# Selective scan in a decoder kernel: B and C as per-row scalars on turned blocks, C taken from turned states by VectorE, ScalarE and GpSimd

**Profile.** One profiled execution on the slowest core, in us unless ns is written; L12 is line 12 of the kernel. 1 busy time (PEld: TensorE's weight loads), 2 busy tenths in 40 slices (PEclk: granted clock), 3 DMA queues, 4 the chain that ended last, 5 costly groups with the idle time before them and its releaser, 6 DMA issues.

```text
span 2350.5 us, 38320 instructions
## 1 busy us (share of the span) xinstructions
PE 1979.8 (84%) x13380; PEld 1440.2 (61%) x13457; DVE 1547.1 (66%) x4059; ACT 1150.5 (49%) x2563; POOL 989.3 (42%) x1470
## 2 busy tenths in 40 slices
PE   6999957899985799855588899589999999997991
PEld 4888844566642456532256577368888787774770
DVE  4866567456668455557576779578887888765333
ACT  2357637334438344327565756055565556552330
POOL 3247751112123111110033446366766767754445
PEclk9999978999995899975798999899999999998995
DMA  6124430000000300010000000411111111135543
GB/s 264 46 77 143 149 117 1 1 2 2 2 29 0 155 3 2 2 38 1 0 1 1 1 1 1 159 41 43 58 42 46 41 42 48 45 105 162 122 135 105
DMA packets 57694, 130.97 MB, mean 56 GB/s; under 512 B 6656, under 2 KB 23552, under 8 KB 55520
## 3 DMA queue, kind: packets, MB, share of 16 engines
q1 hardware_dynamic: 52656, 115.80, 14.5%
q0 software_dynamic: 4560, 12.46, 2.5%
q10 hardware_dynamic: 288, 0.26, 0.0%
HBM read 100.31 MB, written 26.08 MB: 54 GB/s over the span
## 4 chain that ended last, share of the span: by engine, by line
PE 49%; DVE 9%; ACT 6%; issue 3%; POOL 2%; DMA 1%; SPq 0%; POOLq 0%; DVEq 0%; ACTq 0%
PE ps L2716 4%; PE ps L2370 4%; PE ps L2738 3%; PE ps L2762 3%; PE ps L3168 3%; PE ps L2770 2%; PE ps L2707 2%; PE ps L2698 2%; PE ps L2699 2%; PE ps L1072 2%; PE ps L2390 2%; PE ps L2726 2%; PE ps L1112 2%; PE ps L2779 1%; PE ps L1139 1%
## 5 line engine op out<-in xcount | busy, mean ns | idle before, releaser
L3026 POOL TENSOR_TENSOR K<-K 128x512 f32<-128x512 f32 x128 | 145.1, 1134 | 146.4 <-DVE K L2823 146.3
L2422 DVE TENSOR_TENSOR_SCAN W<-W,ps 128x512 f32<-128x512 f32 x128 | 153.9, 1214 | 60.1 <-PE ps L2370 28.6
L2370 PEld LDWEIGHTS ps<-K 128*128 128x128 f32 x1024 | 135.7, 198 | 80.0 <-issue 44.3
L2287 POOL TENSOR_TENSOR W<-W,K 128x512 f32<-128x512 f32 x64 | 95.4, 1491 | 209.0 <-PE ps L2393 96.6
L1305 ACT ACTIVATE K<-ps 128x768 f32<-128x768 f32 (+1 forms) x128 | 110.5, 864 | 147.7 <-PE ps L1112 146.1
L2966 ACT ACTIVATE K<-ps,K 128x256 f32<-128x256 f32 x128 | 60.6, 474 | 213.2 <-DVE K L2807 213.2
L2370 PE MATMUL ps<-K 128*128 128x128 f32 x1024 | 142.5, 285 | 24.4 <-DVE W L2422 24.1
L237 POOL TENSOR_SCALAR Z<-Z 128x1 f32<-128x1 f32 x80 | 19.0, 237 | 318.3 <-DVE Z L232 318.3
L2818 DVE TENSOR_SCALAR K<-ps,K 128x128 f32<-128x128 f32 x384 | 130.9, 403 | 27.5 <-POOL K L3043 27.1
L1350 POOL CAST K<-K 128x8 bf16<-128x8 f32 x64 | 15.0, 234 | 288.4 <-issue 157.0
L2716 PE MATMUL ps<-K 128*128 128x256 f32 x512 | 131.8, 380 | 0.7 <-ACT K L2985 0.7
(11 more groups left out here) (527 smaller groups left out, 5770.4 us busy)
## 6 DMA issues: line engine op xcount, KB each, us to landing
W<-split_weights SPq DMA_DIRECT2D x32, 768.0 KB, 4.4
split_weights<-W SPq DMA_DIRECT2D x40, 384.0 KB, 2.6
W<-in_m SPq DMA_DIRECT2D x32, 256.0 KB, 4.5
results<-K SPq DMA_DIRECT2D x63, 128.0 KB, 2.4
W<-split_weights SPq DMA_DIRECT2D x1, 5376.0 KB, 16.9
W<-in_wproj SPq DMA_DIRECT2D x16, 256.0 KB, 3.0
W<-in_m SPq DMA_DIRECT2D x32, 128.0 KB, 5.5
W<-split_weights SPq DMA_DIRECT2D x1, 3072.0 KB, 20.5
```

The lines of the kernel that those rows point to most:

```text
L2287: return eng.e.tensor_tensor(self.y[i % 5], self.st[i % 3], self.Crow[s % 4], ALU.mult)
L2370: m = e.matmul(ps[1 + 2 * (n % 2)][:, b * 128:(b + 1) * 128], self.dtuT[h][:, i, b * 128:(b + 1) * 128], self.diag[s % 4][:, b * 128:(b + ...
L2422: e.tensor_tensor_scan(self.st[i % 3], self.a[i % 3], ps[1 + 2 * (i % 2)][:, :], 0.0, ALU.mult, ALU.add).then_inc(*sig.up("m scan"))
L3026: e.tensor_tensor(Pv, Pv, st[:, 4:6].unsqueeze(2).to_broadcast([128, 2, 256]), ALU.mult).then_inc(*sig.up("x scaled"))
```

**Starting point.**

| | before |
|---|---|
| median of 3 runs | 2356.9 us (2353.18 to 2362.48) |
| profiled execution, its own time | 2352.48 us |
| its span | 2350.5 us |
| busy over the span: PE / DVE / ACT / POOL | 84% / 66% / 49% / 42% |
| mean granted TensorE clock | 0.923 |
| the scan's items | 1174.9 to about 1477 us of the span |

**Task.**

```
xz = x @ W_in;  xp, z = split(xz)
xc = silu(conv1d(xp) + conv_b)                 # kernel size 3, per channel
dt_in, Bm, Cm = split(xc @ W_x)                # 128, 16 and 16 columns
dt = softplus(dt_in @ W_dt + b_dt);  A = -exp(A_log)
h_t = exp(dt_t * A) * h_(t-1) + dt_t * B_t * u_t      # per channel and state, u = xc
y_t = sum over the 16 states of h_t * C_t
out = ((y + xc * D) * silu(z)) @ W_out
```

**Change tried.** Scan and exponential stay as they are. `dt*u` of all four channel blocks is kept turned, so that rows are on partitions; per state (a group S of four items) each 128-row block of it is scaled by B as a per-partition scalar, two blocks by ScalarE and two by GpSimd, and TensorE turns the result back, 4 transposes for an item, in place of the matmuls with the diagonal. Once four items are scanned, TensorE turns their states (16 transposes into four PSUM banks), and the states are multiplied by C as a per-partition scalar: blocks 0 and 1 by VectorE, which adds to a sum in memory in the same instruction, and blocks 2 and 3 by ScalarE, whose results GpSimd adds to the sum. At the end of a half TensorE turns the sums back and adds the D term (SUMS). The sums by identity matmuls, the spread rows of C and their bf16 split go. The parts of the diff below stand in this order: the order of the items, the new functions, and then what TensorE, VectorE, ScalarE and GpSimd issue.

```diff
+    GATES, SUMS, BACK = ((0, range(55, 61)), (1, range(90, 96))), ((0, range(72, 80)), (1, range(133, 141))), ((0, range(80, 88)), (1, range(141, 149)))
+    BY_DVE, BY_ACT = (0, 1), (2, 3)
-        self.items = [(h, s, i) for h in range(2) for s0 in range(0, 16, 2) for i in range(4) for s in (s0, s0 + 1)]
+        self.items = [(h, s, i) for h in range(2) for s in range(16) for i in range(4)]
...
+    def product(self, t, m):
+        sig, S, i = self.sig, m // 4, m % 4
+        t.wait_ge(sig["m scaled act"], 2 * S + 2)
+        t.wait_ge(sig["m scaled pool"], 2 * S + 2)
+        t.wait_ge(sig["m scan"], m - 2)
+        for b in range(4):
+            o = t.e.transpose(self.ps[1 + m % 3][:, b * 128:(b + 1) * 128], self.scaled[S % 2][:, b, i * 128:(i + 1) * 128],
+                              self.g.ident)
+        o.then_inc(*sig.up("m bu"))
+
+    def turn_states(self, t, m):
+        sig, S, i = self.sig, m // 4, m % 4
+        t.wait_ge(sig["m scan"], m + 1)
+        t.wait_ge(sig["m kept"], self.alone)
+        t.wait_ge(sig["m taken dve"], len(self.BY_DVE) * S)
+        t.wait_ge(sig["m taken act"], len(self.BY_ACT) * S)
+        for b in range(4):
+            o = t.e.transpose(self.ps[4 + b][:, i * 128:(i + 1) * 128], self.st[m % 6][:, b * 128:(b + 1) * 128], self.g.ident)
+        o.then_inc(*sig.up("m states turned"))
+
+    def scale_at(self, n, blocks):
+        S, k = divmod(n + 5, 4)
+        if 0 <= S < 32 and k in blocks:
+            yield S, blocks.index(k)
+
+    def take_at(self, n, blocks):
+        S, k = divmod(n - 7, 4)
+        for b in blocks[2 * k:2 * k + 2] if len(blocks) > 2 else blocks[k:k + 1]:
+            if 0 <= S < 32:
+                yield S, b
...
-            if 0 <= n < self.N:
-                h, s, i = self.items[n]
-                t.wait_ge(sig["m kept"], self.number["turn", h, i] + 1)
-                t.wait_ge(sig["m diagonal"], 16 * h + s + 1)
-                t.wait_ge(sig["m scan"], n - 1)
-                for b in range(4):
-                    m = e.matmul(ps[1 + 2 * (n % 2)][:, b * 128:(b + 1) * 128],
-                                 self.dtuT[h][:, i, b * 128:(b + 1) * 128], self.diag[s % 4][:, b * 128:(b + 1) * 128],
-                                 start=True, stop=True)
-                m.then_inc(*sig.up("m bu"))
...
+            if 0 <= n + 1 < self.N:
+                self.product(t, n + 1)
+            if 5 <= n < self.N + 3 and n % 4 in (1, 2):
+                for m in (0, 1):
+                    self.turn_states(t, (n - 5) // 4 * 4 + 2 * (n % 4 - 1) + m)
...
+            for S, b in self.take_at(n, self.BY_DVE):
+                h, s = divmod(S, 16)
+                v.wait_ge(sig["m states turned"], 4 * S + 4)
+                col, acc = self.BC[h][:, b, 16 + s:17 + s], self.acc[h][:, b, :]
+                if s:
+                    m = e.scalar_tensor_tensor(acc, ps[4 + b][:, :], col, acc, ALU.mult, ALU.add)
+                else:
+                    m = e.tensor_scalar(acc, ps[4 + b][:, :], col, None, ALU.mult)
+                m.then_inc(*sig.up("m taken dve"))
...
+            for S, b in self.scale_at(n, (2, 3)):
+                h, s = divmod(S, 16)
+                a.wait_ge(sig["m bu"], 4 * S - 4)
+                e.activation(self.scaled[S % 2][:, b, :], self.dtuT[h][:, b, :], ACT.Copy,
+                             scale=self.BC[h][:, b, s:s + 1]).then_inc(*sig.up("m scaled act"))
+            for S, b in self.take_at(n, self.BY_ACT):
+                a.wait_ge(sig["m states turned"], 4 * S + 4)
+...
+                    a.wait_ge(sig["m added"], k - 2)
+                    to = self.part[k % 3]
+                e.activation(to, ps[4 + b][:, :], ACT.Copy, scale=self.BC[h][:, b, 16 + s:17 + s]).then_inc(*sig.up("m taken act"))
...
-        for i in range(1, self.N, 2):
-            self.read_item(p, i).then_inc(*sig.up("m read odd"))
-            if self.items[i][2] % 2 == 0:
-                self.read(p, i + 1)
-                y = self.y[i % 5]
-                e.tensor_tensor(y, self.y[(i - 1) % 5], y, ALU.add).then_inc(*sig.up("m paired"))
+        for S in range(-2, 32):
+            if S >= 0 and S % 16:
+                h = S // 16
+                for j, b in enumerate(self.BY_ACT):
+                    k = len(self.BY_ACT) * (S - 1 - h) + j
+                    acc = self.acc[h][:, b, :]
+                    p.wait_ge(sig["m taken act"], len(self.BY_ACT) * S + j + 1)
+                    p.wait_ge(sig["m added"], k - len(self.BY_ACT) + 1)
+                    e.tensor_tensor(acc, acc, self.part[k % 3], ALU.add).then_inc(*sig.up("m added"))
+            if S + 2 < 32:
+                h, s = divmod(S + 2, 16)
+                for b in (2, 3):
+                    p.wait_ge(sig["m bu"], 4 * S + 4)
+                    e.tensor_scalar(self.scaled[S % 2][:, b, :], self.dtuT[h][:, b, :], self.BC[h][:, b, s:s + 1], None,
+                                    ALU.mult).then_inc(*sig.up("m scaled pool"))
```

More of the change, by code:

```diff
@@ L2234 @@
 class L3Attn:
-    FIRST, N, LAST = -17, 128, 142
-    FRONT = ((0, range(-17, 2)), (1, (*range(5, 29, 2), *range(30, 55, 4))))
-    GATES, BACK = ((0, range(55, 61)), (1, range(84, 90))), ((0, range(71, 79)), (1, range(134, 142)))
+    FIRST, N, LAST = -22, 128, 149
+    FRONT = ((0, range(-22, -3)), (1, (*range(5, 29, 2), *range(30, 55, 4))))
+    GATES, SUMS, BACK = ((0, range(55, 61)), (1, range(90, 96))), ((0, range(72, 80)), (1, range(133, 141))), ((0, range(80, 88)), (1, range(141, 149)))
+    BY_DVE, BY_ACT = (0, 1), (2, 3)
     def __init__(self, g):
@@ L2248, in __init__ @@
         a, w, c = Area(g.K, 2560, WKCOLS), Area(g.W, 0, 6272), Area(g.C, PL["bq0"][0], PL["convw"][0])
-        self.A, self.sel = a.new(64), a.new(32, dt=BF16)
+        late = Area(g.W, 20992, WCOLS)
+        self.A = a.new(64)
         self.xc, self.dt, self.dtuT = ([a.new(4, 512) for _ in range(2)] for _ in range(3))
         self.dtu = a.ring(2, 512)
[L2252 to L2256, removed]
-        self.items = [(h, s, i) for h in range(2) for s0 in range(0, 16, 2) for i in range(4) for s in (s0, s0 + 1)]
-        front = [[("x", h, j) for j in range(4)] + [("rows", h, j) for j in range(2)] + [("columns", h, 0)]
-                 + [("dt", h, j) for j in range(4)] + [("turn", h, j) for j in range(4)] for h in range(2)]
[L2260 to L2266, removed]
+        self.xp, self.diagD = a.ring(2, 2, 258), a.new(4, 128)
+        self.BC = a.ring(2, 4, 32)
+        self.st, self.part = a.ring(6, 512), a.ring(3, 512)
+        self.D, self.a, self.acc = w.new(512), w.ring(4, 512), [w.new(4, 512), self.dt[0]]
+        self.scaled = [late.new(4, 512) for _ in range(2)]
+        self.tmp = c.ring(4, 512)
+        self.items = [(h, s, i) for h in range(2) for s in range(16) for i in range(4)]
+        front = [[("x", h, j) for j in range(4)] + [("rows", h, 0), ("columns", h, 0)]
+                 + [("dt", h, j) for j in range(4)] + [("turn", h, j) for j in range(4)] for h in range(2)]
+        order = front[0] + front[1] + [(kind, h, j) for h in range(2) for kind in ("z", "sum", "out") for j in range(4)]
+        self.number, self.alone, self.tail = {use: n for n, use in enumerate(order)}, len(front[0]), len(order) - 8
     def during(self, pieces, n):
@@ L2274, in bank @@
     def bank(self, u):
+        if u >= self.tail:
+            return self.ps[1 + (u - self.tail) % 3]
         return self.ps[7 * (u % 2) if u < self.alone else 0]
[L2277 to L2287, removed]
-    def free(self, t, u):
-        t.wait_ge(self.sig["m kept"], u - 1 if u < self.alone else u)
-    def last(self, h, s, i=3):
-        return self.items.index((h, s, i))
+    def free(self, t, u):
+        t.wait_ge(self.sig["m kept"], u - 1 if u < self.alone else u - 2 if u >= self.tail + 3 else u)
+    def product(self, t, m):
[25 more added lines that the diff above has]
+                yield S, b
     def sp(self, d):
@@ L2312, in pe @@
                     m.then_inc(*sig.up("m made"))
-                elif ph in (7, 8):
+                elif ph == 7:
                     t.wait_ge(sig["m silu"], 4 * h + 4)
-                    rows, c0, c1 = ((128, 0, 128), (96, 128, 224))[ph - 7]
-                    u = self.number["rows", h, ph - 7]
+                    u = self.number["rows", h, 0]
                     self.free(t, u)
                     for i in range(4):
-                        m = e.matmul(self.bank(u)[0:rows, :], Wx[:, i, c0:c1], self.xc[h][:, i, :], start=i == 0, stop=i == 3)
+                        m = e.matmul(self.bank(u)[:, :], Wx[:, i, 0:128], self.xc[h][:, i, :], start=i == 0, stop=i == 3)
                     m.then_inc(*sig.up("m made"))
@@ L2325, in pe @@
                         for i in range(4):
-                            m = e.matmul(self.bank(u)[:, b * 16:(b + 1) * 16], self.xc[h][:, i, b * 128:(b + 1) * 128],
-                                         Wx[:, i, 128:144], start=i == 0, stop=i == 3)
```

(106 more changed lines are left out.)

**Outcome.** Run time went up by 5.8%.

The changed kernel takes 2494.09 us (median of 4 runs, 2489.72 to 2500.43) against 2358.07 us for the kernel before (median of 4 runs, 2353.18 to 2362.48): a ratio of 1.058, 95% interval 1.055 to 1.061, 136 us more. The profiled execution took 2497.36 us, with a span of 2495.2 us and a mean granted clock of 0.880 (before 0.923).

What follows compares the result with a forecast made beforehand. Instruction order was to close a ring, mostly at half clock: about 12.4 us a group, 397 for 32, plus 35 other work and 12 start and tail, 444 against 302 us, 142 more: 2495 us, range 2400 to 2560.

Steps and rivals of the forecast that it cites:

- a ring of TensorE, ScalarE and GpSimd: In the scan, instruction order makes each group wait a whole round: 9.5 us at full clock, 13.1 at half.
- a group of four items: In the scan, one round at mostly half clock was put at about 12.4 us, against 9.4 before.
- the burst of 32 transposes: TensorE's transposes for one group were put at 3.6 us at full clock or 7.2 at half.
- GpSimd's scaling: Two GpSimd scalings by B in each round, put at about 1.1 us each by the addition's row.
- The handovers: Passing work between engines in one round was put at 0.5 us, by estimate.
- 3.2 summed: Part of the round: two takes with an exponential between, 0.59 + 0.71 + 0.59 us, and one addition, 1.29.
- The clock: TensorE, idle over 5 us each turn, was expected mostly at half clock, as after 3.17 us idle in an earlier row.
- 32 rounds: The scan was counted as 32 groups at about 12.4 us each, 397 us.
- other work on the ring: The second half's preparation, the sums and the table loads were to add about 35 us where they fall there.
- start and tail: The start and tail were to add 12 us to the rounds.
- the other way that the prediction drew from it: If transposes never raise TensorE's clock, a group takes 13.1 us and the kernel about 2520 us; no separate chance given.
- The strongest way to the other side: GpSimd and ScalarE run ahead, VectorE's 6.6 us a group sets the pace, about 2315 us; faster was given 0.08.

**Why the prediction was right, and where its parts were not.**

The prediction was 2495 us, between 2400 and 2560, and the kernel took 2494 us. It said that the order of instructions closes a ring of TensorE, ScalarE and GpSimd, that TensorE would rest so long in each round that its transposes would run mostly at half clock, and that a group of four items would take about 12.4 us in place of 9.4.

- The main cause is that ring, shown by one move. GpSimd's program has the additions for group S ahead of the scalings for S+2, and TensorE's program has the first products of S+2 ahead of turning the states of S+1, so each group waits for a whole round through TensorE, ScalarE and GpSimd. With GpSimd's two scalings issued ahead of its two additions, and every instruction otherwise the same, the kernel took 2332 us: 162 us less than the changed kernel, more than the whole loss of 136 us, and 1.2% below the kernel before (0.988, interval 0.984 to 0.992). In that order the same work makes the stage shorter than before, 323.5 against 352.2 us; in the changed kernel's order it takes 487.2.
- The group was foretold at 12.4 us; where no other work is mixed in, seven groups of the changed kernel took 85.8 us (1512.6 to 1598.4), 12.26 each. Inside it two misses cancel: TensorE rested 6.48 us, foretold at 5.9, and the burst of 32 transposes took 5.8 us on average (12.26 less 6.48), foretold at 6.5.
- In the rest, GpSimd's scaling was mis-sized: 1.57 us each, where 1.1 had been guessed from its addition of 1.29 us. The handovers, put at 0.5 us without a row behind them, came to about 0.2 us in all (6.48 us less 0.69 for the first take, 2.49 for the additions and 3.11 for the scalings). From ScalarE's first take to the end of the additions it was 3.3 us, against 3.2 summed, but by another path: the sum had both takes, the exponential between them and one addition, while in the trace the second take was done at 1535.6 us and GpSimd was still at its first addition until 1535.8, so one take and both additions were on the path. That the two come out alike is luck.
- The clock went as foretold in kind: 0.50 after each rest, a mean of 0.70 over 87 us without other work. A burst lay between the 3.6 us of full clock and the 7.2 of half, as the clock rose to 1.00 inside it. With extra matmuls put into TensorE's rest the clock there stayed at 1.00, the burst took 3.7 us, a group 10.2, and the kernel 2472 us; where the second half's preparation lengthened the round, the extra matmuls gained nothing.
- One link's price was checked on its own: with one of GpSimd's two scalings moved to ScalarE the rest fell by 1.55 us, a group without other work by 2.0 us, and the kernel took 2452.5 us, 42 us less.
- The total agrees better than its terms, and to that extent by luck. The prediction counted 32 rounds (397 us), 35 us of other work on the ring and 12 us for start and tail, 444 us. The trace has 28 rounds between the first scaling that follows the ring and the last (1192.4 to 1598.4 us, 406 us): 343 us if all had taken 12.26, which leaves 63 us for preparation, gates, and the first half's sums and output. Start and tail, from the first product at 1188.7 us to the last block of output matmuls at 1626.4, took 32 us more: 438 us. Too many rounds, and too little other work, start and tail, cancelled. The 142 us forecast were added to the one profiled execution of 2352 us; against the median of 2358 the rise was 136.
- In the changed kernel the clock rose from 0.50 (1540 to 1541 us) to 1.00 (1543 to 1544 us) within a burst in which TensorE did nothing but transposes, and with the ring open it stood at 1.00 over 32 us of transposes alone, in which TensorE was busy for 23.71 us. The Trainium skill ("TensorE: Matmul & The Clock Gate", Part 4: PE-mode transpose) says that the full clock does not engage for transposes, as they do not count as busy time in the same way. The traces here do not agree with it for these float32 transposes, and the other way that the prediction drew from it, 13.1 us a group and about 2520 us, did not come.
- The strongest way to the other side, that the ring does not close and VectorE sets the pace at about 2315 us (its terms, 211 and 47 us in place of 302, give 2309), was wrong for this kernel, but near what lay behind the ring: with it open VectorE was busy 32.00 of 32 us in a stretch without other work, GpSimd 31.47, and the time was 2332 us. VectorE's group took 5.75 us there in place of 6.6, as three scans in a row took 3.44 us and not three times 1.21.

**What to carry to other kernels.**

Before summing engine times, follow each in-order program once round: if engine X issues a late consumer's work (an addition for S) ahead of an early producer's (a scaling for S+2), the waits of several engines can close into one circle, as they did here. A stage in which no engine is busy for much more than half of the time (53% at most from 1190 to 1600 us here), while each waits for the next in a circle, may be bound by order, and moving one block of instructions is a cheap test of it. Here TensorE paid for the ring twice: 6.48 us of rest in a round of 12.26, and about 2.0 us by the half clock after it.

**What the runs showed of the hardware that was not expected.**

In the changed kernel GpSimd's multiplication of a 128x512 float32 tile by a per-partition scalar took 1.57 us, longer than its addition of two such tiles (1.28 us) and more than twice ScalarE's same scaling (0.71 us), though it reads one tile less. And 128x128 float32 transposes alone raised TensorE's granted clock from 0.50 to 1.00 (1540 to 1544 us) and, with the ring open, left it at 1.00 for 32 us.
